# Decoder layer with a windowed cross-attention: written-out order on every engine, quantised feed forward turned in float32, last context product in two parts

### What does this kernel compute?

```python
# x: 8 x 56 x 256; ctx: 8 x 1500 x 256; seg: 8 x 56, all below 128
x = layernorm(x + self_attention(x, Wqkv, Wproj))             # 16 heads of 16, causal
x = layernorm(x + cross_attention(x, ctx, seg, W_kvc, ...))   # 16 heads, latent keys of 64 + 64 rotary,
                                                             # keys seg-8 .. seg only, then @ W_o
def linear_bit(x, w, g):
    xn = g * (x * rsqrt(mean(x * x) + 1e-8))
    scale = 127 / clip(max(abs(xn)), 1e-4)
    xq = clip(round(xn * scale), -128, 127) / scale
    s = mean(abs(w))
    return xq @ (round(tanh(w / (s + 1e-8))) * arctanh(s)).T
h = silu(linear_bit(x, w1, g1)) * linear_bit(x, w2, g2)       # 256 -> 1024
x = layernorm(x + linear_bit(h, w3, g3))                      # 1024 -> 256
```

### What was edited?

- The loop over steps is replaced by a written list of calls for every engine, with another interleaving. The list of TensorE waits explicitly for banks that come free. The transposes of `turn_h(0)`, `turn_h(1)` and everything after the up products now stand behind the last `context_out`.
- `context_out` is two calls of four products. The last batch's context is copied in two halves (`take_context_half`), so that the first four products of the last tile need only the first half of its heads.
- Quantised activations stay in float32 with the rounding constant still added. TensorE turns them in float32, and ScalarE subtracts the constant in the copy out of PSUM. VectorE's separate subtraction into bf16 goes away, for both quantisations. The hidden activations are turned and copied in halves through bank 6; the down product uses the second half of bank 7 (before: banks 2 and 0, shared with the cross-attention).
- The gain of the first quantisation moves from GpSimd to VectorE and is applied to the mean-free row before it is normalised. The root mean square comes from the variance, as a second column of the layer norm's `pow`, so ScalarE's `square_x` and GpSimd's `rms_x` go away. The normalised row is written later (`norm2`).
- All 16 copies `xturned` are on ScalarE.

```diff
-            def context_out(t):
-
-                pe.wait_ge(s_xo, 2 * t + 2)
-                if t >= 1:
-                    pe.wait_ge(s_xres, t)
-                for p in range(XP):
+            def context_out(t, half):
+
+                if half == 0:
+                    pe.wait_ge(s_xo, 2 * t + 2)
+                for p in range(4 * half, 4 * half + 4):
                     last = mm(bank[7][0:R, 0:E], ctxt[:, p, t * R:(t + 1) * R], wvo[:, p, :], start=(p == 0), stop=(p == XP - 1))
-                last.then_inc(s_xy, 1)
-
+                if half:
+                    last.then_inc(s_xy, 1)
 
             def turn_x(t):
 
-                pe.wait_ge(s_xq, t + 1)
-                if t >= 1:
-                    pe.wait_ge(s_xqt, t)
-                ob = bank[6][:, :].bitcast(BF16)
                 for g in range(2):
+                    pe.wait_ge(s_xq, 2 * t + g + 1)
                     for c in range(EC):
                         i = g * EC + c
-                        last = turn(ob[:, i * R:(i + 1) * R], xq[:, t % 2, g, c * P:(c + 1) * P], identb[0:R, 0:R])
+                        last = turn(bank[6][:, i * R:(i + 1) * R], xg[:, t % 2, g, c * P:(c + 1) * P], ident[0:R, 0:R])
                 last.then_inc(s_xqp, 1)
...
-            def turn_h(t):
-
-                pe.wait_ge(s_hq, 2 * t + 1)
-                if t >= 1:
-                    pe.wait_ge(s_hqt, t)
-                ob = bank[2][:, :].bitcast(BF16)
-                for k in range(8):
-                    if k == 4:
-                        pe.wait_ge(s_hq, 2 * t + 2)
-                    last = turn(ob[:, k * R:(k + 1) * R], hq[:, t % 2, k * P:(k + 1) * P], identb[0:R, 0:R])
+            def turn_h(k):
+
+                t, hf = k // 2, k % 2
+                pe.wait_ge(s_hq, k + 1)
+                for i in range(4):
+                    last = turn(bank[6][:, i * R:(i + 1) * R], hg[:, t % 2, hf, i * P:(i + 1) * P], ident[0:R, 0:R])
                 last.then_inc(s_hqp, 1)
 
-            def down(t):
-
-                pe.wait_ge(s_hqt, t + 1)
-                if t >= 1:
-                    pe.wait_ge(s_r3, t)
-                else:
+            def down(t, *taken):
+
+                if t == 0:
                     pe.wait_ge(s_wrnd, 6)
                 for k in range(8):
-                    last = mm(bank[0][0:R, 0:E], hqt[:, k, :], wt[2][:, k, :], start=(k == 0), stop=(k == 7))
+                    if k % 4 == 0:
+                        pe.wait_ge(s_take, taken[k // 4])
+                    last = mm(bank[7][0:R, E:2 * E], hqt[:, k, :], wt[2][:, k, :], start=(k == 0), stop=(k == 7))
                 last.then_inc(s_y3, 1)
...
-                for k in range(STEPS):
-                    if k < KS:
-                        xscores(k)
...
+                xscores(0)
...
+                xturn(4)
+                xscores(7)
+                context_out(0, 0)
+                xturn(5)
+                context_out(0, 1)
+                xvalues(4)
...
+                xscores(15)
+                xvalues(11)
+                xturn(12)
+                pe.wait_ge(s_h, 3)
+                up(3, 2)
+                pe.wait_ge(s_xres, 2)
+                context_out(2, 0)
+                xturn(13)
+                context_out(2, 1)
+                xvalues(12)
+                xturn(14)
+                xvalues(13)
+                xturn(15)
+                xvalues(14)
+                pe.wait_ge(s_xo, B)
+                xvalues(15)
+                pe.wait_ge(s_xres, 3)
+                context_out(3, 0)
+                pe.wait_ge(s_xo, B + 1)
+                context_out(3, 1)
+                pe.wait_ge(s_take, 2)
+                turn_x(2)
+                pe.wait_ge(s_h, 4)
+                up(4, 3)
+                pe.wait_ge(s_xexp, KS)
+                up(5, 3)
+                pe.wait_ge(s_take, 3)
+                turn_x(3)
+                pe.wait_ge(s_take, 4)
+                turn_h(0)
...
+                pe.wait_ge(s_take, 10)
+                turn_h(6)
+                pe.wait_ge(s_take, 11)
+                turn_h(7)
+                pe.wait_ge(s_r3, 3)
+                down(3, 11, 12)
...
-            def square_x(t):
-                act.wait_ge(s_ln, RT + t + 1)
-                if t >= 1:
-                    act.wait_ge(s_sq, t)
-                nc.scalar.activation(junk[:, 0:E], x2[:, t, :], ACT.Square, accum_out=fs[:, t, 0:1]).then_inc(s_sq, 1)
+                nc.scalar.activation(segm[:, :], mhalf[0:1, 0:1], ACT.Exp)
+
+            def take(dst, src):
+
+                nc.scalar.activation(dst, src, ACT.Copy, bias=-MAGIC).then_inc(s_take, 1)
...
-            def take_h(t):
-                act.wait_ge(s_hqp, t + 1)
+            def take_h(k):
+                t, hf = k // 2, k % 2
                 if t >= 1:
                     act.wait_ge(s_y3, t)
-                copy(hqt[:, :, :].rearrange("p k s -> p (k s)"), bank[2][:, :].bitcast(BF16)[:, 0:8 * R]).then_inc(s_hqt, 1)
+                act.wait_ge(s_hqp, k + 1)
+                take(hqt[:, 4 * hf:4 * hf + 4, :].rearrange("p k s -> p (k s)"), bank[6][:, 0:4 * R])
...
+                def xturned(k):
+                    act.wait_ge(s_xptp, k + 1)
+                    if k >= 2:
+                        act.wait_ge(s_xop, k - 1)
+                    copy(xpt[:, k % 2, :, :].rearrange("p h k -> p (h k)"), bank[0][:, 0:4 * R]).then_inc(s_xpt, 1)
...
+                def take_context_half(hf):
+                    act.wait_ge(s_xop, 2 * B - 1 + hf)
+                    copy(ctxt[:, 4 * hf:4 * hf + 4, (B - 1) * S:B * S], bank[2][:, hf * 4 * S:(hf + 1) * 4 * S].rearrange("p (h s) -> p h s", h=4)).then_inc(s_xo, 1)
+
+                tanh_w(0)
+                xexp(0)
+                tanh_w(1)
+                take_nope(4)
+                xexp(1)
+                xexp(2)
+                xturned(0)
...
+                xturned(15)
+                take_context_half(0)
+                take_context_half(1)
+                take_x(2)
+                gate(4)
+                gate(5)
+                take_x(3)
...
+                if n == 1:
+                    link(nc.vector.tensor_scalar(veps[:, n, t, 0:1], mv[:, n, t, 1:2], LN_EPS, None, ALU.add))
+                    nc.vector.scalar_tensor_tensor(veps[:, n, t, 1:2], veps[:, n, t, 0:1], RMS_EPS, mv[:, n, t, 1:2], ALU.mult, ALU.add).then_inc(s_var[n], 1)
...
-            def norm2(t):
-                normal(1, t, res[:, t % 2, :], x2[:, t, :], s_ln)
-
-
-            def scale_x(t):
-                f = fs[:, t, :]
-                v.wait_ge(s_gx, t + 1)
-                nc.vector.tensor_reduce(f[:, 2:4], xg[:, :, :], AXX, ALU.max, apply_absolute_value=True).then_inc(s_xg, 1)
+            def gain_x(t):
+                if t == 0:
+                    v.wait_ge(s_g, 48)
+                if t >= 2:
+                    v.wait_ge(s_xqp, t - 1)
+                link(nc.vector.scalar_tensor_tensor(xg[:, t % 2, :, :], res[:, t % 2, :].unsqueeze(1).broadcast_to([R, 2, E]), mv[:, 1, t, 0:1], g12[:, :, :], ALU.subtract, ALU.mult))
+                link(nc.vector.tensor_reduce(fs[:, t, 2:4], xg[:, t % 2, :, :], AXX, ALU.max, apply_absolute_value=True))
 
             def quant_x(t):
                 f = fs[:, t, :]
                 if t == 0:
                     v.wait_ge(s_watan, 1)
                     link(nc.vector.tensor_scalar(watan[:, :], wone[:, 0, :], 0.5, None, ALU.mult))
-                v.wait_ge(s_xg, t + 1)
-                v.wait_ge(s_rr, t + 1)
-
-                link(nc.vector.tensor_scalar(f[:, 4:6], f[:, 2:4], f[:, 1:2], 1e-4, ALU.mult, ALU.max))
-                inverse = mark(nc.vector.reciprocal(f[:, 6:8], f[:, 4:6]))
-                worth = mark(nc.vector.scalar_tensor_tensor(f[:, 10:12], f[:, 4:6], 1.0 / 127.0, watan[0:R, 0:2], ALU.mult, ALU.mult))
-                after(inverse)
-                factor = mark(nc.vector.tensor_scalar(f[:, 8:10], f[:, 6:8], f[:, 1:2], 127.0, ALU.mult, ALU.mult))
-                after(worth)
+                v.wait_ge(s_rstd[1], t + 1)
+                root = rstd[:, 1, t, 1:2]
+                link(nc.vector.tensor_scalar(f[:, 4:6], f[:, 2:4], root, 1e-4, ALU.mult, ALU.max))
+                link(nc.vector.reciprocal(f[:, 6:8], f[:, 4:6]))
+                link(nc.vector.tensor_scalar(f[:, 8:10], f[:, 6:8], root, 127.0, ALU.mult, ALU.mult))
+                for g in range(2):
+                    nc.vector.tensor_scalar(xg[:, t % 2, g, :], xg[:, t % 2, g, :], f[:, 8 + g:9 + g], MAGIC, ALU.mult, ALU.add).then_inc(s_xq, 1)
+
+            def norm2(t):
+                f = fs[:, t, :]
+                link(nc.vector.scalar_tensor_tensor(f[:, 10:12], f[:, 4:6], 1.0 / 127.0, watan[0:R, 0:2], ALU.mult, ALU.mult))
                 nc.vector.tensor_scalar(f[:, 14:15], f[:, 10:11], 0.5, None, ALU.mult).then_inc(s_f, 1)
-                after(factor)
-                for g in range(2):
```

(272 more changed lines are left out.)

327 lines of the change are left out of this document (157 added, 170 removed).

### What does the profiler show before the change?

The page is one execution under the profiler, slowest core; times in us unless marked ns, Lnnn a source line. Parts: engine busy times, 40 slices in busy tenths (PEclk is TensorE's granted clock), DMA queues, the critical chain, the costliest instruction groups (busy, mean ns, idle before and its releaser), DMA issues.

```text
span 192.4 us, 2894 instructions
## 1 busy us (share of the span) xinstructions
PE 144.3 (75%) x967; PEld 100.7 (52%) x967; DVE 121.6 (63%) x297; ACT 94.8 (49%) x266; POOL 75.5 (39%) x85
## 2 busy tenths in 40 slices
PE   6999979997998799999569999979708850064050
PEld 1446955555786578778347667647306630061040
DVE  3055463866499656999711465657899689908822
ACT  0236633656492359699664492975641143024110
POOL 6203921392124605565322380576381067103401
PEclk9999999999999999999958999999985896558555
DMA  5999999900000000000000000000000000000001
GB/s 166 383 346 279 409 244 400 309 18 5 2 0 0 3 0 0 0 3 0 2 0 0 2 3 2 0 0 0 0 0 3 0 24 24 2 5 24 0 3 29
DMA packets 5408, 12.94 MB, mean 67 GB/s; under 512 B 1661, under 2 KB 3294, under 8 KB 4750
## 3 DMA queue, kind: packets, MB, share of 16 engines
q1 hardware_dynamic: 5102, 12.19, 19.4%
q10 hardware_dynamic: 288, 0.52, 0.9%
HBM read 12.25 MB, written 0.46 MB: 66 GB/s over the span
## 4 chain that ended last, share of the span: by engine, by line
PE 43%; DVE 19%; issue 16%; ACT 11%; POOL 7%; DMA 2%; SPq 0%; POOLq 0%; DVEq 0%; ACTq 0%
PE banks L522 9%; PE banks L595 5%; PE banks L473 5%; PE banks L311 4%; PE banks L374 3%; ACT lower L854 3%; PE banks L612 3%; ACT big L688 2%; PE banks L422 2%; PE banks L383 2%; DMA lower<-in_wqk 2%; PE banks L593 2%; ACT w_t L721 2%; PE banks L441 2%; POOL big L1351 2%
## 5 line engine op out<-in xcount | busy, mean ns | idle before, releaser
L1396 POOL TENSOR_TENSOR lower<-lower,xrec 112x512 f32<-112x512 f32 x16 | 17.4, 1087 | 34.9 <-DVE xrec L1174 34.9
L688 ACT ACTIVATE lower<-banks 128x448 f32<-128x448 f32 (+2 forms) x31 | 15.1, 490 | 22.1 <-PE banks L311 11.3
L854 ACT ACTIVATE lower<-banks,xmax 112x128 f32<-112x128 f32 x64 | 22.6, 370 | 6.5 <-DVE xmax L1168 6.5
L1331 POOL TENSOR_TENSOR rstd<-veps,mhalf 112x1 f32<-112x1 f32 x12 | 6.8, 567 | 44.1 <-DVE veps L940 43.8
L311 PE MATMUL banks<-identb,stage 112*128 112x112 bf16 x48 | 4.6, 261 | 24.9 <-DVE stage L1149 24.9
L1168 DVE TENSOR_REDUCE xmax<-banks 112x4 f32<-112x512 f32 x16 | 11.0, 687 | 17.5 <-PE banks L595 17.2
L595 PE MATMUL banks<-ka,big 128*112 128x128 f32 x128 | 19.0, 293 | 0.0
L595 PEld LDWEIGHTS banks<-ka,big 128*112 128x112 f32 x128 | 15.6, 184 | 3.8 <-issue 3.8
L311 PEld LDWEIGHTS banks<-identb,stage 112*128 112x128 bf16 x48 | 3.7, 121 | 26.6 <-DVE stage L1149 19.6
L311 PE MATMUL banks<-cst,lower 112*128 112x112 f32 (+1 forms) x104 | 15.5, 274 | 2.6 <-POOL lower L1396 2.6
L688 ACT ACTIVATE stage<-banks 128x448 bf16<-128x448 bf16 (+1 forms) x8 | 5.6, 729 | 23.7 <-PE banks L311 23.7
(11 more groups left out here) (153 smaller groups left out, 326.6 us busy)
## 6 DMA issues: line engine op xcount, KB each, us to landing
stage<-in_w_o SPq DMA_DIRECT2D x1, 2048.0 KB, 13.2
stage<-in_w SPq DMA_DIRECT2D x2, 1024.0 KB, 17.0
stage<-in_w_ukuv SPq DMA_DIRECT2D x2, 512.0 KB, 7.9
kv_t<-in_kv_win SPq DMA_DIRECT2D x1, 1024.0 KB, 8.6
kv_n<-in_w SPq DMA_DIRECT2D x1, 1024.0 KB, 21.6
stage<-in_w_uq SPq DMA_DIRECT2D x1, 768.0 KB, 6.6
lower<-in_x_t ACTq DMA_DIRECT2D x2, 256.0 KB, 3.6
lower<-in_wqk SPq DMA_DIRECT2D x2, 256.0 KB, 4.2
```

The lines of the kernel that those rows point to most:

```text
L688: return nc.scalar.activation(dst, src, ACT.Copy, scale=scale)
L854: last = nc.scalar.activation(xprob[:, k % 3, i, :], bank[4 + k % 2][0:R, i * WIN:(i + 1) * WIN], ACT.Exp, bias=xmax[:, k % 3, i:i + 1], a ...
L1396: g.tensor_tensor(xprob[:, (k - 1) % 3, :, :], xprob[:, (k - 1) % 3, :, :], xrec[:, (k - 1) % 3, :].unsqueeze(2).broadcast_to([R, 4, WIN]) ...
```

### How long did it take before?

| what | value |
|---|---|
| time before, median of 3 runs | 192.99 us (191.11 to 193.55) |
| profiled execution, its own time | 194.26 us |
| span of the profiled execution | 192.4 us |
| TensorE matmul busy | 144.3 us, 75% |
| VectorE busy | 121.6 us, 63% |
| ScalarE busy | 94.8 us, 49% |
| GpSimd busy | 75.5 us, 39% |
| share of the chain that ended last: TensorE, VectorE, issue, ScalarE, GpSimd | 43%, 19%, 16%, 11%, 7% |

### Did it help?

Change in run time: -12.7%.

The changed kernel takes 168.05 us (median of 4 runs, 167.50 to 168.22), beside 192.36 us of the kernel before: a ratio of 0.873 (95% interval 0.867 to 0.880), 24.3 us less. The prediction was 178, with a range of 170 to 187: the direction was right, the gain was about 1.6 times the 15 us that were forecast.

The account below looks back on a forecast made before the run. It took TensorE to bound the cross-attention, then a dependent feed-forward chain, mostly VectorE work with waits. Gains of 3 + 8 + 7 = 18 us, less 3 held back, gave 193 - 15 = 178 us, 8 times in 10 between 170 and 187.

Parts of the forecast that it names:

- The early product of the first tile: Cross-attention, 95 to 105 us: the first context product, in two parts around the transposes, was to bring back some 3 us.
- The last context product's wait: Last context product, from 145.79 us: with the transposes ahead of it later, 6 us of wait and about 2 us go.
- Half of the product ahead of the last copy: Last context product: half running ahead of the last copy, counted with the later transposes in the 8 us; no separate size.
- The end behind the last residual: From 153.69 us to the end, 192.4: quantising directly behind the residual and dropping bf16 subtractions take 7 of 38.7 us.
- The 3 us held back for new waits: Kept off the 18 us for head-of-line waits in fixed lists and hidden transpose halves sharing one bank.
- The halves of the hidden transposes: Feed forward: sharing one bank, part of the 3 us kept back; in the 198 us counter-case they serialise the end.
- The six copies that ScalarE took over: Counter-case in the attention: ScalarE, busy 8.24 of 10 us from 85 to 95, holds it; 5 us lost, 198 us.
- The rewritten operations: Feed forward behind the last residual: the bf16 subtractions go, counted within the 7 us without a size of their own.

### Why was the prediction too small?

The main cause of the 24.3 us is the new order of the calls. With the new operations in the old order the kernel took 188.57 us; the changed kernel takes 168.05, 20.5 us less. (That difference holds the copies of six attention steps that ScalarE took over as well, which no run undid alone.) The order starts the feed forward of the first tile 10.5 us earlier, counted from the first scores of the cross-attention, and leaves fewer gaps. From the first tile's residual (the addition behind its context product) to the second's, TensorE then has no gap (12.24 of 12.24 us busy). From there to 155 us VectorE is the bound (44.42 of 47.50 us busy): with its 12 subtractions put back into the new order the kernel took 173.43 us, so 4.9 us of work on VectorE cost 5.2 to 5.4 us of time. From the first residual to the end VectorE idled for 26.7 us before and for 10.9 us after.

**The early product of the first tile: right place, priced too low. This is the step that failed.** The prediction saw that TensorE was busy for only 7.60 of 10 us between 95 and 105 us and took 3 us for filling this hole. With this product put back to its old place, and the other engines' lists moved along with it, the kernel took 173.94 us, 5 to 6 us more; with the product alone put back and VectorE's list left waiting for it, 178.46 us, some 10 us more. In the trace of the first of these two runs the price is 5.3 us from the second tile's residual on, and nothing of it is made up later: in the changed kernel TensorE is full up to that residual, and VectorE nearly full behind it. Of the 5.3 us, 2.2 are more idle time of TensorE ahead of the scores of step 9, 1.6 are the same products at a lower mean clock (0.95 in place of 1.00), and 1.5 come behind them, 1.15 of them a wait of TensorE for the first tile's quantisation on VectorE. So the idle share, which the prediction read, was the smaller part of the price. Nor is this product all that the stretch gained: from the first scores to the first residual it took 40.9 us before, 37.2 with the product and the lists put back, and 30.4 after. The difference of 3.7 us between the first two was not taken apart.

**The last context product's wait: wrong mechanism.** The prediction counted 6 us that TensorE idled ahead of the hidden transposes, and 2 us by which the last context product behind them was slow, as lost. With those transposes and the calls that follow them issued one step later in the old kernel, so that the last product stood ahead of them, the time was 193.32 beside 192.58 us (ratio 1.002, 0.997 to 1.006). Two things lay under the wait. ScalarE's copy of the context, which the product needs, was itself held in ScalarE's list by squares that waited for VectorE, so that TensorE then idled for 5.73 us in place of 6.22. And VectorE, which had no gap from 135.3 to 151.1 us in the old kernel, was the one that both waits led to. The prediction named VectorE's subtraction as what ended the wait of 6.22 us, but did not ask whether VectorE could have come to it sooner. It also gave those transposes to tile 1; in the old table's count they are those of tile 0, the first. What the stretch from the first to the last residual gained in the changed kernel is 5.0 us (45.1 to 40.0).

**Half of the product ahead of the last copy: worth nothing.** With the last context copied in one piece the kernel took 167.68 us, beside 168.05.

**The end behind the last residual: about right.** Forecast were 7 of 38.7 us; the trace shows 38.7 before and 30.4 after, 8.3 us. With the new operations in the old order the stretch was still 37.7 us, so about 1 us of the 8.3 came without the order. That the rest comes of quantising the last tile directly behind its residual, instead of behind the previous tile's gating, is argued from the two traces (4.1 us from the residual to the transposes, 14.7 before); no run undid it alone. Nor did a run take apart what the order of VectorE's list between the residuals gives.

**The 3 us held back for new waits were not needed.** The prediction kept them for calls that would wait in the new fixed lists. The halves of the hidden transposes share one PSUM bank and four times wait for its copy, by about 0.7 us each, beside a VectorE that is busy for 8.9 to 9.4 of 10 us. The six copies that ScalarE took over did not hold the attention: the scores of step 7 started 24.4 us after the first ones, and 24.3 us before.

By stretches the traces gain 10.5 us from the first scores to the first residual, 5.0 to the last one and 8.3 to the end, together 23.8, where the prediction's terms were 3, 8 and 7 less 3 held back. The rewritten operations, which the prediction counted within the last 7 us, brought some 4 us in the old order (ratio 0.980, 0.973 to 0.987).

The Trainium skill's page "Perfetto Trace Analysis" says, under "Optimization Strategy", that in kernels whose most-contended engine changes over time performance may be improved "by interleaving those regimes". The trace agrees: before, VectorE was busy 2.07 of 10 us from 95 to 105 us, in the cross-attention, and idled 26.7 us behind the first residual; after, it is busy 8.61 of 10 us there and idles 10.9 us.

### What carries over to other kernels?

Price a product that is issued earlier by how much sooner the work behind it can start, not by the idle share of the hole it fills: here the extra idle time was 2.2 of 5.3 us, and a lower clock and a wait for the first tile's quantisation made up the rest. Before a long wait is counted as lost time, follow its releaser: here that engine was busy without a gap, so moving the wait gave nothing, and a second wait lay right under it, in another engine's list. When one engine's list is changed, move the lists of the others along; an early consumer that waits for a late producer cost as much again here (10 us against 5 to 6).

### What did the runs show of the hardware?

- The same first ten float32 products (128 x 448) took 4.04 us in some profiled executions and up to 6.65 us in others, in unchanged code and with a granted clock of 1.00 shown for the stretch; from 4.9 to 8.9 us the record has 6 of them in one case and 11 in the other. What decides it wasn't tried. It shifts everything behind it, so stretches were compared from a later landmark.
- ScalarE's copy of 448 columns out of PSUM took 0.54 us both from bf16 without and from float32 with the constant added: the subtraction that cost VectorE 0.43 us for each 512 columns, where it was put back, costs ScalarE nothing. Four float32 transposes of 112 x 128 took 0.55 us at the full clock, four bf16 ones 0.36.
- GpSimd's power of two columns took 1.07 to 1.14 us where one column took 0.55 to 0.65 us; the second column was not free, but VectorE worked beside it.
- Two table loads of ScalarE stand behind the last exponentials of step 7, of 1.28 us each (94.09 and 95.61 in the kernel after). The Trainium skill's page "ScalarE: Activation LUTs" has, under "What ACT_TABLE_LOAD costs", about 1283 ns for a load and about 1380 ns for a drain with it. The load agrees; a drain of that length is not in this trace, where the two loads and their two functions took 3.0 us from 94.09 to 97.11.
